# A rearranged opening of the first attention, with queries and keys projected in plain fp32

## The diff under test

Queries and keys of the first attention are projected by one fp32 matmul for each half instead of three fp32r products; the high and low parts of their weights, their buffers and their semaphores go. The constants are loaded by the sync queue ahead of the context tokens; the second part of the q and k weights follows the context, and the first value weights follow the first part of the cross-attention's weights. TensorE projects heads 0 and 1, runs six matmuls on zeros (ten ahead of the heads become five), then scores head 0, multiplies the first value and output weights, projects head 2 and transposes the context. The context's norm becomes one pass of ScalarE with a scale and a shift, the shift being made by GpSimd. The first value projections move from steps 2 and 3 to step 3, the first key tile from step 2 to step 3, and one tile (number 10) from the loop to behind it.

```diff
@@ tiles of the cross-attention's keys and values, matmuls on zeros
-    KV_MID = {8: 6, 9: 8}
-    KV_END = {2: 0, 3: 1, 4: 2, 5: 3, 6: 4, 7: 5, 8: 7, 9: 9, 10: 10}
-    KV_NORM, KV_LATE = range(11, 15), range(15, 16)
+    KV_MID = {3: 0, 8: 6, 9: 8}
+    KV_END = {3: 1, 4: 2, 5: 3, 6: 4, 7: 5, 8: 7, 9: 9}
+    KV_NORM, KV_LATE = range(10, 15), range(15, 16)
-    IDLE_START, IDLE_LN2, IDLE_T, IDLE_S, IDLE_LN3 = 10, 10, 3, 6, 8
+    IDLE_START, IDLE_ROPE, IDLE_LN2, IDLE_T, IDLE_S, IDLE_LN3 = 5, 6, 10, 3, 6, 8
@@ sync queue
             aw_part(0)
             sp.dma_start(a_rope, a["a_rope"]).then_inc(in_rope, 16)
+            sp.dma_start(const[:], a["const"]).then_inc(in_const, 16)
+            sp.dma_start(ctx_tok[:], a["ctx_tok"]).then_inc(in_ctx, 16)
             aw_part(1)
-            sp.dma_start(ctx_tok[:], a["ctx_tok"]).then_inc(in_ctx, 16)
+            xw_part(0)
             wvo_part(0)
-            xw_part(0)
             aw_part(2)
@@ TensorE
-            for k in range(AH + 4):
-                for u in ((0, 1) if k == 0 else (k + 1,)):
-                    if u < AH:
-                        pe.wait_ge(p_xT, 2)
-                        pe.wait_ge(*((a_wlo, min(u + 1, 3)) if u < 4 else (a_wlo2, u // 2 - 1)))
-                        wait(pe, a_rot, u - 1)
-                        for j in range(2):
-                            ws = slice(u * 256 + j * P, u * 256 + j * P + P)
-                            last = mm3(pe, PS[:, QK + u % 2, j * S:(j + 1) * S],
-                                       aw_hi[:, ws], aw_lo[:, ws], xT_hi[:], xT_lo[:])
-                        last.then_inc(a_qk, 1)
+            def head_rows(u):
+                pe.wait_ge(in_xT, 16)
+                pe.wait_ge(in_aw[u // 2], 16)
+                wait(pe, a_rot, u - 1)
+                for j in range(2):
+                    ws = slice(u * 256 + j * P, u * 256 + j * P + P)
+                    last = pe.matmul(PS[:, QK + u % 2, j * S:(j + 1) * S], aw[:, ws], xT[:], start=True, stop=True)
+                last.then_inc(a_qk, 1)
+
+            head_rows(0)
+            head_rows(1)
+            keep_clock(pe, IDLE_ROPE, bank(YB))
+            for k in range(1, AH + 4):
+                if k == 1:
+                    head_scores(0)
+                    value_output_weights(0)
+                u = k + 1
+                if u < AH:
+                    head_rows(u)
+                if k == 1:
+                    pe.wait_ge(ln_c.out, CT)
+                    for t in range(CT):
+                        last = pe.transpose(PS[:, CB, t * P:(t + 1) * P], ctx_tok[:, t, :], ident)
+                    last.then_inc(c_T, 1)
...
-                if k in (2, 3, 6, 7):
...
+                if k in (3, 6, 7):
+                    head_values(k // 6, k % 6 % 3)
                 if k in KV_MID:
                     kv_tile(KV_MID[k])
                 u = k - 1
+                if 1 <= u < AH:
+                    head_scores(u)
+                if k == 3:
+                    head_values(0, 1)
@@ ScalarE
-            split_aw(2)
-            act.wait_ge(c_neg, 1)
+            high_xw(0)
+            act.wait_ge(c_off, 1)
             for t in range(CT):
-                act.activation(ctx_tok[:, t, :], ctx_tok[:, t, :], ACT.Identity, bias=c_mean[:, t:t + 1])\
-                   .then_inc(c_sub, 1)
+                act.activation(ctx_tok[:, t, :], ctx_tok[:, t, :], ACT.Identity, bias=c_shift[:, t:t + 1],
+                               scale=ln_c.r[:, t:t + 1]).then_inc(ln_c.out, 1)
@@ VectorE
-            for c in range(2):
-                cs = slice(*AW_PARTS[c])
-                dve.wait_ge(in_aw[0], 16)
-                dve.tensor_copy(aw_hi[:, cs], aw[:, cs]).then_inc(a_whi, 1)
-                dve.wait_ge(a_whi, c + 1)
-                low_aw(c)
...
-                    dve.wait_ge(a_whi2, 1)
-                    low_aw(2)
@@ GpSimd
-                if k == 1:
-                    ln_rstd(pool, ln_c)
...
-                if k > 0 and aw_step(k) is not None:
-                    low_aw(aw_step(k))
+                if k == 0:
+                    ln_rstd(pool, ln_c)
+                    pool.wait_ge(ln_c.rstd, 1)
+                    pool.wait_ge(c_neg, 1)
+                    pool.tensor_tensor(c_shift[:], c_mean[:], ln_c.r[:], ALU.mult).then_inc(c_off, 1)
```

More of the change, by code:

```diff
@@ L112, in build @@
     warm = sb("warm", [P, CT])
-    zero = sb("zero", [P, 1])
-    c_mean = sb("c_mean", [P, CT])
+    c_mean, c_shift = sb("c_mean", [P, CT]), sb("c_shift", [P, CT])
     x_tok = sb("x_tok", [P, NT, D])
@@ L136, in build @@
     experts = arena_a[:, 0:E * N_EXP].rearrange("p (e n) -> p e n", e=E)
-    aw_hi, aw_lo = sb("aw_hi", [P, AH * 256], F32R), sb("aw_lo", [P, AH * 256], F32R)
     wvo_hi, wvo_lo = sb("wvo_hi", [P, 512], F32R), sb("wvo_lo", [P, 512], F32R)
@@ L255, in ln2_apply @@
                               ALU.subtract, ALU.mult).then_inc(done, 1)
-    p_warm, p_mask, p_xT, p_idle, p_half, p_zero = sems("p_warm p_mask p_xT p_idle p_half p_zero")
-    a_whi, a_wlo, a_whi2, a_wlo2, a_W, a_wvhi, a_wvlo, a_V, a_vsb = sems(
-        "a_whi a_wlo a_whi2 a_wlo2 a_W a_wvhi a_wvlo a_V a_vsb")
+    p_warm, p_mask, p_xT, p_idle, p_half = sems("p_warm p_mask p_xT p_idle p_half")
+    a_W, a_wvhi, a_wvlo, a_V, a_vsb = sems("a_W a_wvhi a_wvlo a_V a_vsb")
     a_qk, a_rot, a_sum, a_S, a_max, a_exp, a_rden, a_prob, a_PT, a_pT, a_PV = sems(
         "a_qk a_rot a_sum a_S a_max a_exp a_rden a_prob a_PT a_pT a_PV")
-    c_neg, c_sub, c_T, c_act, c_hi, c_lo = sems("c_neg c_sub c_T c_act c_hi c_lo")
+    c_neg, c_off, c_T, c_act, c_hi, c_lo = sems("c_neg c_off c_T c_act c_hi c_lo")
     l_T, l_act, l_res, m_x1b = sems("l_T l_act l_res m_x1b")
@@ L322, in kv_columns @@
             slice(XV + 512 * n, XV + 512 * n + 512)
-    IDLE_START, IDLE_LN2, IDLE_T, IDLE_S, IDLE_LN3 = 10, 10, 3, 6, 8
+    IDLE_START, IDLE_ROPE, IDLE_LN2, IDLE_T, IDLE_S, IDLE_LN3 = 5, 6, 10, 3, 6, 8
     COPY_ACT = (0, 1)
     QK_BANK = (0, 1, 2, 7)
-    AW_PARTS = [(0, 256), (256, 512), (512, 1024), (1024, 1536), (1536, 2048)]
-    def aw_step(k):
-        return {1: 3, 3: 4}.get(k)
     def xw_step(k):
-        return {1: 0, 3: 1, 4: 2, 6: 3}.get(k)
+        return {3: 1, 4: 2, 6: 3}.get(k)
     with nc.Block() as block:
@@ L432, in _, with head_scores @@
             keep_clock(pe, IDLE_START, bank(YB))
-            for k in range(AH + 4):
-                for u in ((0, 1) if k == 0 else (k + 1,)):
-                    if u < AH:
-                        pe.wait_ge(p_xT, 2)
-                        pe.wait_ge(*((a_wlo, min(u + 1, 3)) if u < 4 else (a_wlo2, u // 2 - 1)))
-                        wait(pe, a_rot, u - 1)
-                        for j in range(2):
-                            ws = slice(u * 256 + j * P, u * 256 + j * P + P)
-                            last = mm3(pe, PS[:, QK + u % 2, j * S:(j + 1) * S],
-                                       aw_hi[:, ws], aw_lo[:, ws], xT_hi[:], xT_lo[:])
-                        last.then_inc(a_qk, 1)
+            def head_scores(u):
+                pe.wait_ge(p_mask, 2)
+                pe.wait_ge(a_sum, u + 1)
+                wait(pe, a_prob, 2 * u - 2)
+                s = PS[:, SB + u % 2, 0:3 * P]
+                q, kk = rot[:, u % 2, 0, 0:S], rot[:, u % 2, 0, S:2 * S]
+                pe.matmul(s, ident16[:], mask16[:, 0:3, :], start=True, stop=False, skip_group_check=True)
+                pe.matmul(s[:, 0:S], q[:, 0:P], kk, start=False, stop=False, skip_group_check=True)
+                pe.matmul(s[:, S:3 * P], q[:, P:S], kk[:, P:S], start=False, stop=True,
+                          skip_group_check=True).then_inc(a_S, 1)
@@ new lines, in head_values @@
+            def head_values(g, t):
+                pe.wait_ge(p_xT, 2)
+                pe.wait_ge(a_wvlo, g + 1)
+                wait(pe, a_vsb, 2 * g + t)
+                ts = slice(t * P, (t + 1) * P)
+                mm3(pe, bank(WV), xT_hi[:, ts], xT_lo[:, ts], wvo_hi[:], wvo_lo[:]).then_inc(a_V, 1)
+            def head_rows(u):
[6 more added lines that the diff above has]
+                last.then_inc(a_qk, 1)
@@ L732, in _, with high_xw @@
             act.activation(warm[:], half[:], ACT.Exp).then_inc(p_warm, 1)
-            act.dma_start(const[:], a["const"]).then_inc(in_const, 16)
             act.dma_start(vec[:], a["vec"]).then_inc(in_vec, 16)
-            def split_aw(c):
-                cs = slice(*AW_PARTS[c])
-                act.wait_ge(in_aw[max(c - 1, 0)], 16)
-                act.copy(aw_hi[:, cs], aw[:, cs]).then_inc(a_whi2, 1)
+            def high_xw(c):
+                cs = slice(XW_CHUNKS[c], XW_CHUNKS[c] + 512)
+                act.wait_ge(in_xw[XW_CHUNKS[c] // 512], 16)
+                act.copy(xw_hi[:, cs], xw[:, cs]).then_inc(x_whi, 1)
             act.wait_ge(in_const, 16)
@@ L763, in high_wvo, with value_copy @@
                 act.copy(wvo_hi[:], bank(WV)).then_inc(a_wvhi, 1)
-            split_aw(2)
-            act.wait_ge(c_neg, 1)
```

(34 more changed lines are left out.)

## The computation

```python
q = jnp.einsum('bim,mhd->bhid', x, wq)      # x (4, 256, 128), 8 heads of 128
k = jnp.einsum('bim,mhd->bhid', x, wk)
v = jnp.einsum('bim,mhd->bhid', x, wv)
q, k = rope(q), rope(k)
s = jnp.einsum('bhid,bhjd->bhij', q, k) / D  # causal mask, then softmax
o = jnp.einsum('bhij,bhjd->bhid', p, v)
attn = jnp.einsum('bhid,hdm->bim', o, wo)
x = layernorm(x + attn)
ctx = layer_norm(context, g, b)              # (4, 512, 128)
k, v = jnp.split(ctx @ Wkv, 2, axis=-1)      # keys and values of the cross-attention
```

## Baseline

| what | before |
|---|---|
| time, median of 3 runs | 148.93 us (148.83 to 149.0) |
| profiled execution, its own time | 148.46 us |
| its span on the slowest core (core 4) | 146.4 us |
| TensorE busy (share of the span) | 128.5 us (88%) |
| VectorE / ScalarE / GpSimd busy | 94.5 / 75.9 / 76.9 us |
| a quarter of the first attention's q and k weights, from issue to landing | 8.6 us (median of 4) |
| rotation tables, from issue to landing | 6.4 us |
| context tokens / value and output weights, from issue to landing | 7.8 / 10.2 us |

### One profiled run, no edit

The page is one execution under the profiler, slowest core; times in us unless marked ns, Lnnn a source line. Parts: engine busy times, 40 slices in busy tenths (PEclk is TensorE's granted clock), DMA queues, the critical chain, the costliest instruction groups (busy, mean ns, idle before and its releaser), DMA issues.

```text
span 146.4 us, 3140 instructions; the slowest of 8 cores (144.4 to 146.4 us)
## 1 busy us (share of the span) xinstructions
PE 128.5 (88%) x1190; PEld 95.1 (65%) x1190; DVE 94.5 (65%) x214; ACT 75.9 (52%) x189; POOL 76.9 (53%) x74
## 2 busy tenths in 40 slices
PE   6616797999999999799999999898999798899980
PEld 2316676899778867565767667464737466599980
DVE  1379259999987675645779777765299993153122
ACT  4223873866687444655633540500579884274650
POOL 2014634599999969889979969943100000120001
PEclk9995559999999999999999999999999999999997
DMA  3999997000000029993000000000000000000000
GB/s 50 264 263 318 326 357 263 10 7 2 0 0 4 0 80 296 265 371 144 4 2 4 0 4 0 0 4 0 0 2 0 4 2 0 4 0 0 0 0 18
DMA packets 4926, 11.24 MB, mean 77 GB/s; under 512 B 808, under 2 KB 1584, under 8 KB 4912
## 3 DMA queue, kind: packets, MB, share of 16 engines
q1 hardware_dynamic: 4624, 10.84, 23.5%
q10 hardware_dynamic: 288, 0.21, 0.6%
HBM read 10.98 MB, written 0.07 MB: 75 GB/s over the span
## 4 chain that ended last, share of the span: by engine, by line
PE 50%; DVE 17%; issue 14%; POOL 6%; DMA 5%; ACT 4%; SPq 1%; POOLq 0%; DVEq 0%; ACTq 0%
PE PS L532 7%; PE PS L574 6%; DMA arena_a<-in_a_w 5%; PE PS L460 4%; PE PS L91 3%; PE PS L92 3%; PE PS L93 3%; PE PS L587 3%; POOL kT L1174 3%; DVE xrd L1014 2%; PE PS L647 2%; DVE arena_x L1010 2%; PE PS L451 2%; DVE f_st L1051 2%; PE PS L661 2%
## 5 line engine op out<-in xcount | busy, mean ns | idle before, releaser
L842 ACT ACTIVATE arena_x<-PS 128x1024 f32<-128x1024 f32 x16 | 15.5, 1022 | 17.2 <-PE PS L532 17.2
L1010 DVE TENSOR_SCALAR arena_x<-arena_x 128x1024 f32<-128x1024 f32 x16 | 16.0, 1023 | 9.8 <-ACT arena_x L842 9.8
L1192 POOL TENSOR_TENSOR arena_a<-arena_a 128x512 f32<-128x512 f32 x8 | 10.7, 1340 | 13.9 <-DVE arena_a L961 13.7
L532 PE MATMUL PS<-qS,kT 32*128 32x256 f32 x256 | 16.1, 387 | 1.4 <-POOL kT L1174 1.0
L574 PE MATMUL PS<-arena_x,xv 128*32 128x256 f32 x256 | 15.4, 381 | 0.4 <-DVE arena_x L1010 0.4
L532 PEld LDWEIGHTS PS<-qS,kT 32*128 32x128 f32 x256 | 12.6, 184 | 4.8 <-issue 2.6
L98 PE MATMUL PS<-idle 128*128 128x512 bf16 x40 | 11.2, 427 | 1.3 <-POOL idle L1179 1.3
L574 PEld LDWEIGHTS PS<-arena_x,xv 128*32 128x32 f32 x256 | 8.0, 110 | 6.6 <-DVE arena_x L1010 1.2
L224 POOL TENSOR_TENSOR ln_r<-ln_r,half 128x1 f32<-128x1 f32 x1 | 0.6, 560 | 21.5 <-DVE ln_r L219 21.5
L903 ACT ACTIVATE k_t<-PS,arena_a 128x128 f32<-128x128 f32 x32 | 9.1, 366 | 5.0 <-PE PS L705 5.0
L1224 POOL TENSOR_TENSOR xs<-arena_x 128x512 f32<-128x512 f32 x8 | 11.3, 1439 | 0.6 <-DVE arena_x L1010 0.6
(11 more groups left out here) (190 smaller groups left out, 325.3 us busy)
## 6 DMA issues: line engine op xcount, KB each, us to landing
arena_a<-in_experts SPq DMA_DIRECT2D x8, 514.0 KB, 9.6
arena_a<-in_a_w SPq DMA_DIRECT2D x4, 256.0 KB, 8.6
arena_a<-in_a_wvo SPq DMA_DIRECT2D x2, 512.0 KB, 10.2
arena_x<-in_x_w SPq DMA_DIRECT2D x4, 256.0 KB, 10.5
xwq<-in_x_w SPq DMA_DIRECT2D x1, 512.0 KB
x_wo<-in_x_wo SPq DMA_DIRECT2D x1, 512.0 KB
f_wqk<-in_f_wqk SPq DMA_DIRECT2D x1, 512.0 KB
arena_a<-in_a_rope SPq DMA_DIRECT2D x1, 256.0 KB, 6.4
```

Source lines behind the costliest of these rows:

```text
L532: last = pe.matmul(PS[:, SB + i, c * S:(c + 1) * S], kT[r, n, part, ks], qS[r, n % 2, part * S:(part + 1) * S], start=(part == 0), stop=(p ...
L842: act.activation(xp[:, s % 2, 2 * m:2 * m + 2, :, :].rearrange("p i c n -> p (i c n)"), PS[:, SB + 2 * m:SB + 2 * m + 2, :].rearrange("p a ...
L1010: dve.tensor_scalar(p, p, CLIP_LO, CLIP_HI, ALU.max, ALU.min).then_inc(x_clip, 1)
L1192: pool.tensor_tensor(rot[:, k % 2, 0, :], rot[:, k % 2, 0, :], rot[:, k % 2, 1, :], ALU.add)\
```

## Timing with the edit

New time over old: 0.976, so faster.

The kernel takes 145.51 us (median of 4 runs, 144.01 to 146.38) where the kernel before, on the same chip, takes 148.91 us. The ratio is 0.976, with a 95% interval from 0.972 to 0.980. The profiled execution took 145.74 us, with a span of 144.0 us on core 4, again the slowest.

What follows compares the result with a forecast made beforehand. The prediction took TensorE to bound the attention loop from 23.87 us on, behind a slow opening. Opening -5.0, dearer projections +0.7 and moved work +0.7 gave -3.6 us, so 145.3 us, range 143.0 to 147.3.

Steps and rivals of the forecast that it cites:

- the splitting of the projection weights: Opening: without the splitting, the third head needs only its weights and the first rotation; third rotation 5 us sooner.
- The size of the opening: Before the attention loop: the third rotation starts near 16 us instead of 21.01 us, 5 us sooner.
- strongest way to the other side: Opening: value-weight stall and half clock leave about 1 us gain, loop loses 1.6, giving 149.5 us; chance of slower 0.09.
- the dearer fp32 projections: Attention loop on TensorE: a head takes 0.86 us instead of 0.72, costing 0.7 us over five heads.
- a value projection and tiles: Attention loop: one value projection and one key tile come in, one tile leaves, costing another 0.7 us.
- TensorE's chain on core 4: Attention loop: TensorE bounds it from 23.87 us until the last head's values, so added matrix work costs time.
- the key tile that was said to come into the loop: Attention loop: one key tile counted as added matrix work, part of the second 0.7 us.
- the second 0.7 us: Attention loop: the charge for one value projection and one key tile coming in and one tile leaving.
- shift whole: Behind the attention loop: all following work moves earlier unchanged, with no cost added to the -3.6 us.

Runs made afterwards that it cites:

- the whole order and three products: The kernel after with projections again in three products and their weights split as before, the new order kept: 144.76 us, ratio 0.980 to the kernel before.
- the new opening alone: Kernel before plus new transfer order, first scores and weight product ahead of third head, split zero matmuls, one-pass context norm; loop steps unmoved: 148.51 us, ratio 1.003.

## Looking back

### Why the number was right and its reason was not

The forecast of 145.3 us, within 143.0 to 147.3, held: 145.51 us. Its cause was wrong, and two of its smaller terms were.

**The cause.** The prediction said that the splitting of the projection weights held up the opening, because TensorE waited 4.20 us for the low part of the third head's weights. This step failed. With plain fp32 alone, in the old order, the kernel took 148.04 us against 148.26 us before (ratio 0.997, interval 0.992 to 1.002), and the third rotation came 1.2 us sooner at the median of the cores, not 5; with the splitting put back into the new order it took 144.76 us against 148.26 us (0.980, 0.971 to 0.989). Even in the kernel before, the third head's projection had ended by 13.9 us on core 4, 7 us ahead of its rotation at 21.01 us.

What brought the gain is the place of the value weights, and of the work around them, in the engines' own order. Before, VectorE made the low part of the value weights ahead of the first head's maximum and of the third rotation. It stood 4.39 us for ScalarE's high part, which came behind the context norm, the context transposes and the weight product, while the first head's scores lay ready. The change makes it a step later, behind the third rotation, and moves ScalarE's part, the first value projections and the first key tile accordingly. These later steps alone took 145.83 us against 148.19 us (0.987, 0.982 to 0.991) and started the third rotation at 13.8 to 15.2 us on all cores; the rest of the new order without them (transfers, first scores and weight product ahead of the third head, context norm in one pass) took 148.51 us (1.003), VectorE waiting 3.70 us on core 4 and starting the third rotation at 18.9 to 19.4 us on all cores. On top of the steps the rest seems to add about 1 us (median span of the cores 142.8 us with the steps alone, 141.8 us with the whole order and three products). The steps were moved and tested as one group; that VectorE's one line does it alone is argued from the wait, not shown. The Trainium skill's page "TensorE: Matmul & The Clock Gate" (section "Architectural detail: the array is 16× 32×32, not 1× 128×128") says that ScalarE and VectorE take their instructions strictly first in, first out. The trace agrees: 4.39 us idle with the next instruction's input ready.

**The size of the opening.** The forecast fits the median of the cores and not the slowest one. It put the third rotation at 16 us, 5 us sooner. The median over the cores went from 20.05 to 15.2 us, 4.85 us sooner; on the slowest core it went from 21.01 to 17.48 us, 3.53 us sooner. The spread is a wait of TensorE: the product of value and output weights now comes before the third head and waits for its transfer. On core 4 it waited 1.74 us and then ran at a granted clock of 0.55 from 13.8 to 17.5 us. With this product put behind the third head the kernel took 143.21 us (0.968, 0.960 to 0.975), and the slowest core started the third rotation at 14.03 us. The prediction named this stall and the half clock as its strongest way to the other side; it is real, but it took only part of the gain, and only on some cores.

**What the loop gives back.** The prediction charged 0.7 us for the dearer fp32 projections and 0.7 us for a value projection and tiles, 1.4 us in all. From the third rotation to the norm the slowest core took 51.13 - 21.01 = 30.12 us before and 48.04 - 17.48 = 30.56 us after: 0.44 us, and 0.42 us at the median of the cores. With plain fp32 alone it is 49.19 - 18.88 = 30.31 us on core 0, where it was 50.14 - 19.99 = 30.15 us before. An fp32 head does take 0.86 us on TensorE, but the added time hardly reaches the end. One failed step was to take TensorE's chain on core 4 for the limit: before, on the seven other cores, the chain of the same loop runs up to about 41 us mainly through VectorE, its rotations above all, and the stretch takes 30.12 to 30.16 us on all eight. Two pieces of a rotation in that chain, kernel before, core 0:

```profile
27.68 0.60 DVE arena_a L957
28.30 0.69 DVE arena_a L961
```

The other failed step was a count: the key tile that was said to come into the loop already stood there. In the kernel before, core 4, it is the matmul with which the prediction lets the loop begin:

```profile
23.87 0.50 PE L91 MATMUL PS<-cT_hi,xw_hi 128*128 128x512 f32 x1 [1.00 <-DVE cT_lo L973]
```

By that count one value projection comes in and one tile leaves, and the second 0.7 us is nothing.

**What follows the loop.** The prediction said that the work behind the attention loop would shift whole with it. It did not. The key and value tile that leaves the loop lands on the next path, ahead of the transposes of the norm. Timeline of the kernel before, core 4, transposes (L499) and the second and third group of scores:

```profile
54.03 0.38 PE L499 MATMUL PS<-const,norm 128*128 128x128 f32 x2
...
56.32 2.01 PE L532 MATMUL PS<-qS,kT 32*128 32x256 f32 x32
...
60.42 2.01 PE L532 MATMUL PS<-qS,kT 32*128 32x256 f32 x32 [1.03 <-POOL kT L1174]
```

The same in the kernel after, core 4 (transposes at L509):

```profile
51.64 0.38 PE L509 MATMUL PS<-const,norm 128*128 128x128 f32 x2
...
53.92 2.01 PE L542 MATMUL PS<-qS,kT 32*128 32x256 f32 x32
...
58.03 2.01 PE L542 MATMUL PS<-qS,kT 32*128 32x256 f32 x32 [1.03 <-POOL kT L1158]
```

From the norm's start to the transposes it was 54.03 - 51.13 = 2.90 us and is 51.64 - 48.04 = 3.60 us; to the last scores shown it was 9.29 us and is 9.99 us. With the later steps alone, which move this tile too, it was 9.99 us; with the new opening alone, which leaves it in the loop, 9.29 us. So the tile costs 0.70 us there. The profile names GpSimd as the releaser of the third group of scores, but that engine had ended 0.98 us earlier (59.44 us, scores at 60.42 us); the path that moved is the one through the transposes, from which it is 6.39 us to these scores both before and after.

**The sum.** On the slowest core the terms are -3.53 + 0.44 + 0.70 = -2.39 us, and its span went from 146.4 to 144.0 us. At the median of the cores they are -4.85 + 0.42 + 0.70 = -3.73 us, and the median span went from 145.4 to 141.7 us. Forecast were -5.0 + 1.4 = -3.6 us, and the time moved by 148.91 - 145.51 = 3.40 us. So the opening gained what was forecast on most cores, but through work that was moved and not through the splitting, and the loop's price of 1.4 us, too high, covered the 0.70 us behind the loop that had not been charged. That the number fits is luck; it proved nothing about the reason.

### What to carry to other kernels

Where an engine runs its instructions in order, look in each engine's timeline for a long idle time in front of an instruction whose result is not needed soon, while the next instruction's input lies ready; moving it behind frees the engine for what is ready, and here a group of such moves gave 1.3%. A wait on the longest chain of one core is not yet the cause: TensorE's 4.20 us and VectorE's 4.39 us stood in the same opening, and taking away the first alone moved the third rotation by 1.2 us and the kernel's time by nothing that is clear of noise. Work moved out of a full loop should be charged where it lands, and with eight cores the arrival of one transfer on the unluckiest core sets the time.

### What the hardware showed that was not expected

The granted clock in the records can be 1.00, the level of 2.4 GHz, while TensorE runs at half of its later pace. In the kernel after, core 4, eight fp32 projection instructions start at 4.82 us and the next matmul at 8.36 us, which is 0.44 us for one, with a granted clock of 1.00 for 5 to 10 us; in the loop four of them take 0.86 us. Their durations add up to 3.75 us. With plain fp32 alone, where ten matmuls on zeros instead of five ran ahead, those of the same eight on core 0 add up to 2.32 us, starting at 5.56 us. What made the first ones slow is not shown; half the pace is what the lower level would give.

The lower clock does not follow from the length of a wait alone. With the new opening alone, TensorE waits 2.10 to 2.12 us for the low part of the value weights on each of the eight cores. Timeline of cores 3 and 4 of that kernel:

```profile
18.63 0.47 PE L91 MATMUL PS<-wvo_hi,xT_hi 128*128 128x512 f32 x1 [2.11 <-DVE wvo_lo L999]
...
18.83 0.47 PE L91 MATMUL PS<-wvo_hi,xT_hi 128*128 128x512 f32 x1 [2.11 <-DVE wvo_lo L999]
```

Both cores show a granted clock of 1.00 for 16.5 to 19.5 us. For 19.5 to 22.5 us core 3 still shows 1.00 and core 4 shows 0.60. In the kernel after, core 6 waited 1.46 us for the value and output weights and kept the full clock, core 4 waited 1.74 us and core 7 2.17 us, and both fell to the lower level (a mean of 0.92 over the first 22 us, core 6 1.00). What else decides is not shown.
